# A chunked long convolution on one core: a new order of work on four engines

## The chip, the cores and the metric

The kernel runs on one core of a Trainium2 chip. The metric is the device time of one execution in microseconds; lower is better. A second figure, the span, is the time from the first to the last instruction in the profiled execution.

## What is computed

```python
def _get_kernel(log_dt, C, log_A_real, A_imag, length):
    Cc = C[..., 0] + 1j * C[..., 1]
    dt = jnp.exp(log_dt)
    A = -jnp.exp(log_A_real) + 1j * A_imag
    dtA = A * dt[:, None]
    P = dtA[:, :, None] * jnp.arange(length, dtype=jnp.float32)
    Cs = Cc * (jnp.exp(dtA) - 1.0) / A
    K = 2.0 * jnp.einsum('hn,hnl->hl', Cs, jnp.exp(P)).real
    return K
mask = (jnp.arange(Lq) < length[:, None]).astype(u.dtype)
u_m = u * mask[:, None, :]
kernel = _get_kernel(log_dt, C, log_A_real, A_imag, Lq)
y = causal_convolution(u_m, kernel)      # written with rfft and irfft of 2 * Lq points
y = y + u_m * D[:, None]
x = x + y * mask[:, None, :]
```

x is 128 batches x 128 channels x 2048 positions in float32; each channel has 64 complex modes. Each of the 128 channels is convolved, for all batches, with its own kernel of 2048 taps.

## The kernel before, in words

Each channel's row of 2048 positions is cut into eight chunks of 256. Within a chunk the convolution is a Toeplitz product (`first_block`, `second_block`, L875 to L881, together a "direct product"). What earlier chunks contribute goes through a state of 128 numbers (64 complex modes) for each batch: a projection of each chunk onto the modes (`projection`, L887), a decay from chunk to chunk, and a readout (`state_product`, L883). Every product is made in three passes of float32r with high and low halves of both operands, so each operand is split: ScalarE copies the high half (L516, L521, L564), VectorE or GpSimd subtracts it for the low half (L715, L719, L723, L440).

The work runs in 129 steps, k = -1 to 127, each with four positions d = 0 to 3. Step k makes chunks 4 to 7 of channel k (called old) and chunks 0 to 3 of channel k+1 (called new) side by side; both halves share one PSUM bank `ps_y[d % 2]`, and VectorE's masked copy (L808) writes them into x in place. In the same step the input of channel k+2 is transposed in four groups (`input_group`, L868, L872) into `ps_split`, its first four chunks are projected into `ps_new`, and chunks 4 to 6 of channel k+1 are projected into `ps_old`. For channel k+3 GpSimd makes the powers of the decay and the readout table (`matrices`, L405; outer products L291, sums L295, skip term L416), and TensorE turns them (`matrices_group`, L859, L864, L865) into `ps_split` as well: five groups a step through two banks. Steps are unrolled by four (u = 0 to 3) in a loop of 31 rounds; the tables for a round (angles, sines, magnitudes, gains) are made in the round before, in five pieces (`table_pieces`, L244) and one block on GpSimd (`tables`, L395).

The state of a chunk goes round three engines: VectorE scales it and adds the projection (L795), ScalarE rotates it in two halves (L555), GpSimd adds the two (L435); then ScalarE and GpSimd split it (L564, L440) for `state_product`.

The order is written by hand for each engine; queues run in order, and waits on counting semaphores tie them. In position d TensorE makes the old direct product, (at d = 0) input groups 0 and 1, (at d = 3) the matrices' turn, the new direct product, input group or projections, then the state products (L931 to L965). SyncE's queue (L347 to L364) holds, per step: the load of x for channel k+3, which waits for the store of channel k-1 out of the same buffer; a store of the kernel row, which waits for the low half of the matrices; the store of channel k, which waits for its last output; and two loads that read that kernel row back as a Toeplitz matrix.

The few lines that set the wait that is spoken of most:

```python
if d == 3 and exists(k, 3):
    matrices_group(k + 3, (u + 3) % UNROLL, group_no(k, 4), group_no(pk, 4) % 2)
if not final(k):
    ins = direct(d, False)
...
eng.wait_ge(q_split, h + 1)
eng.wait_ge(splits, t + 1)
```

## Time and profile before

| what | value |
|---|---|
| median of 3 runs | 1787.17 us (1783.9 to 1787.62) |
| the profiled execution, its own time | 1788.03 us |
| its span | 1786.3 us |
| DMA | 306.60 MB, mean 172 GB/s |
| mean granted TensorE clock | 0.999 of full speed (2.4 GHz) |

The span is 1.7 us shorter than the time of the same execution; what is said of the trace is measured against 1788.03. In the rows below, PE is TensorE's matmul, PEld its weight load, DVE VectorE, ACT ScalarE, POOL GpSimd, SP SyncE. A timeline merges like instructions; "x3" counts them, and a bracket gives the idle time before and what ended it. A line of a group ends with the busy time, the mean of one in ns, the idle time before and who ended it.

### The profile page before, as it was taken

The page shows a single profiled execution, that of the slowest core. Times are in us where ns is not written, and L with a number is a line of the kernel's source. Part 1 is how long each engine was busy: PE and PEld are TensorE (multiplying, and loading weights), DVE is VectorE, ACT ScalarE, POOL GpSimd, SP SyncE. Part 2 cuts the span into 40 slices and gives each one's busy share as a digit, 9 for nine tenths or more (in the row PEclk, how much of TensorE's full clock was granted, in tenths as well). Part 3 has the DMA queues.
Part 4 walks back from the last instruction along what each step waited for, and adds up shares of the span by engine and source line. Part 5 has one row for each costly group of instructions (what it writes and reads, how often), then busy time and mean ns, then how long its engine had stood idle before and what let it go on. Part 6 is the DMA issues. An engine that isn't in the chain of part 4 may idle for free.

```text
span 1786.3 us, 48909 instructions
## 1 busy us (share of the span) xinstructions
PE 1642.6 (92%) x12804; PEld 1573.5 (88%) x12804; DVE 1274.6 (71%) x3351; ACT 1365.2 (76%) x3605; POOL 1388.5 (78%) x2947
## 2 busy tenths in 40 slices
PE   3999999999999999999999999999999999999998
PEld 2889898888898898988988988988989889889888
DVE  6677776777776777767777767777677777677775
ACT  3777777778777777777777777777777777777776
POOL 4787787787788777878877887778788778878775
PEclk9999999999999999999999999999999999999999
DMA  2355555565455444545544554445455445545554
GB/s 88 117 183 167 179 175 176 179 174 176 167 185 181 170 173 177 184 162 185 177 174 161 189 186 161 182 171 182 161 186 184 165 167 185 183 161 185 171 180 155
DMA packets 81186, 306.60 MB, mean 172 GB/s; under 512 B 10897, under 2 KB 48402, under 8 KB 48530
## 3 DMA queue, kind: packets, MB, share of 16 engines
q1 hardware_dynamic: 81170, 306.42, 50.6%
q8 instruction: 6, 0.10, 0.0%
q14 instruction: 10, 0.08, 0.0%
HBM read 167.90 MB, written 138.48 MB: 172 GB/s over the span
## 4 chain that ended last, share of the span: by engine, by line
PE 24%; issue 21%; DVE 20%; POOL 15%; ACT 14%; DVEq 2%; DMA 2%; POOLq 1%; ACTq 1%; SPq 0%
PE ps_y L846 14%; POOL state_f L435 5%; ACT state_rotated L555 5%; DVE state_scaled L795 4%; PE ps_split L872 4%; DVE readout L723 4%; POOL state L440 4%; PE ps_old L846 2%; DVE u1lo L715 2%; ACT toeplitz_proj_k L516 2%; POOL readout_f L295 2%; POOL prod L291 2%; PE ps_new L846 2%; DVE u2lo L715 2%; DVE red L610 2%
## 5 line engine op out<-in xcount | busy, mean ns | idle before, releaser
L555 ACT ACTIVATE state_rotated<-state_f,lam 64x128 f32<-64x128 f32 x1536 | 614.6, 400 | 39.2
L435 POOL TENSOR_TENSOR state_f<-state_scaled,state_rotated 128x128 f32<-128x128 f32 x768 | 350.4, 471 | 242.8 <-DVE state_scaled L795 211.8
L440 POOL TENSOR_TENSOR state<-state_f,state 128x128 fp32r<-128x128 f32 x896 | 428.6, 497 | 104.4 <-ACT state L564 104.4
L846 PE MATMUL ps_y<-readout,state 128*128 128x256 f32 x2688 | 422.2, 288 | 1.7 <-POOL state L440 1.6
L564 ACT ACTIVATE state<-state_f 128x128 fp32r<-128x128 f32 x896 | 248.0, 306 | 202.4 <-POOL state_f L435 191.2
L846 PEld LDWEIGHTS ps_y<-readout,state 128*128 128x128 f32 x2688 | 371.1, 190 | 12.4 <-POOL state L440 2.2
L808 DVE COPY_PREDICATED x<-mask,ps_y 128x512 f32<-128x512 uint8 x508 | 373.6, 735 | 9.8 <-issue 3.5
L872 PE MATMUL ps_split<-ident,x 128*128 128x128 f32 x2048 | 312.6, 281 | 19.2 <-DVE toeplitz_proj_k L715 12.5
L872 PEld LDWEIGHTS ps_split<-ident,x 128*128 128x128 f32 x2048 | 218.6, 142 | 36.2 <-DVE toeplitz_proj_k L715 29.7
L846 PE MATMUL ps_y<-toeplitz_proj_k,u0hi 128*128 128x256 f32 (+1 forms) x1024 | 183.8, 272 | 0.8 <-DMA toeplitz_proj_k<-k_pad 0.8
L846 PE MATMUL ps_y<-toeplitz_proj_k,u3hi 128*128 128x256 f32 (+1 forms) x1024 | 183.4, 271 | 0.0
L846 PE MATMUL ps_y<-toeplitz_proj_k,u2hi 128*128 128x256 f32 (+1 forms) x1024 | 183.0, 271 | 0.0
L846 PE MATMUL ps_y<-toeplitz_proj_k,u1hi 128*128 128x256 f32 (+1 forms) x1024 | 182.6, 271 | 0.0
L715 DVE TENSOR_TENSOR toeplitz_proj_k<-ps_split,toeplitz_proj_k 128x512 fp32r<-128x512 f32 x128 | 88.5, 691 | 114.9 <-ACT toeplitz_proj_k L516 114.9
L291 POOL TENSOR_TENSOR prod<-xg_tab,y_tab 128x272 f32<-128x272 f32 x254 | 161.3, 659 | 1.1 <-DVE xg_tab L284 1.1
L715 DVE TENSOR_TENSOR u3lo<-ps_split,u3hi 128x512 fp32r<-128x512 f32 x128 | 85.5, 689 | 106.5 <-ACT u3hi L516 106.5
L846 PEld LDWEIGHTS ps_y<-toeplitz_proj_k,u0hi 128*128 128x128 f32 x1024 | 158.4, 191 | 1.2 <-issue 1.2
L291 POOL TENSOR_TENSOR prod<-x_tab,y_tab 128x256 f32<-128x256 f32 x254 | 154.4, 630 | 6.0 <-DVE toeplitz_proj_k L715 3.2
L846 PEld LDWEIGHTS ps_y<-toeplitz_proj_k,u1hi 128*128 128x128 f32 x1024 | 157.4, 190 | 0.0
L846 PEld LDWEIGHTS ps_y<-toeplitz_proj_k,u2hi 128*128 128x128 f32 x1024 | 157.3, 190 | 0.0
L846 PEld LDWEIGHTS ps_y<-toeplitz_proj_k,u3hi 128*128 128x128 f32 x1024 | 157.0, 189 | 0.0
L864 PE MATMUL ps_split<-ident,powers 128*128 128x128 f32 x256 | 56.0, 301 | 107.8 <-DVE readout L723 103.2
(172 smaller groups left out, 3696.9 us busy)
## 6 DMA issues: line engine op xcount, KB each, us to landing
x<-in_x SPq DMA_DIRECT2D x128, 1024.0 KB, 5.4
out<-x SPq DMA_DIRECT2D x127, 1024.0 KB, 4.4
toeplitz_proj_k<-k_pad SPq DMA_DIRECT2D x256, 128.0 KB, 4.1
k_pad<-toeplitz_proj_k SPq DMA_DIRECT2D x128, 32.0 KB, 2.0
out<-x SPq DMA_DIRECT2D x1, 640.0 KB, 4.6
out<-x SPq DMA_DIRECT2D x3, 128.0 KB, 2.2
c_in<-in_L_cond_C SPq DMA_DIRECT2D x1, 64.0 KB
k_pad<-zero SPq DMA_DIRECT2D x1, 64.0 KB, 11.4
```

The lines of the kernel that those rows point to most:

```text
L291: eng.tensor_tensor(products[i][:, 0:n * AR].rearrange("p (a r) -> p a r", r=AR), hi_b[i], lo_b[i], ALU.mult).then_inc(step_done, 1)
L435: eng.tensor_tensor(SF[:, p, :], Tr[:, p, :], Zr[:, p, :], ALU.add).then_inc(s_next, 1)
L440: eng.tensor_tensor(S[:, p, 1, :], SF[:, p, :], S[:, p, 0, :].bitcast(F32), ALU.subtract).then_inc(s_split, 1)
L555: eng.activation(Zr[half, p, :], SF[other, src, :], ACT.Copy, scale=lam[other, r, 1:2]).then_inc(rotated, 1)
L564: eng.activation(S[:, place(d, old), 0, :], SF[:, place(d, old), :], ACT.Copy).then_inc(s_hi, 1)
L715: eng.tensor_tensor(dst, ps_split[b][:, :], hi.bitcast(F32), ALU.subtract).then_inc(splits, 1)
L723: eng.tensor_tensor(Q[:, r, 1, 0:NQ], Qf[:, r % 2, 0:NQ], Q[:, r, 0, 0:NQ].bitcast(F32), ALU.subtract).then_inc(q_split, 1)
L795: eng.scalar_tensor_tensor(Tr[:, p, :], SF[:, src, :], lam[:, r, 0:1], projected[:, P * d:P * (d + 1)], ALU.mult, ALU.add).then_inc(scaled, 1)
L808: ins = eng.copy_predicated(both_, mask[:, kd, :, :], bank[:, :].rearrange("p (h n) -> p h n", h=2))
L846: ins = eng.matmul(dst, lhs[i == 2], rhs[i == 1], start=first and i == 0, stop=i == 2, skip_group_check=True)
L864: eng.transpose(ps_split[b][:, P * j:P * (j + 1)], Wf[:, r % 2, P * j:P * (j + 1)], ident[:, :])
L872: ins = eng.transpose(ps_split[b][:, P * j:P * (j + 1)], x_all[:, r, P * J:P * (J + 1)], ident[:, :])
```

## The change

No matmul is added or removed. On the four compute engines the order inside a step is written out anew:

- TensorE: input groups 0 and 1 first; state products of a chunk come after direct products of the next one, the matrices' turn after input group 3, the `ps_old` projection near the end of the step.
- PSUM: the matrices' turn gets a bank of its own, `ps_mat`; `ps_old` has one bank where it had two. Input groups alternate the two `ps_split` banks.
- GpSimd: the readout of channel k+3 is made at the head of the step, its powers in the later half of the step before; old and new states have semaphores of their own. The tables for the next round are staged in `tab_next` in small pieces and copied to `tab` in one instruction.
- ScalarE and VectorE: their parts follow the same order; table operations are spread over the steps of a round.
- SyncE's code is unchanged.

The core of the diff, in this order: the buffers, the shared parts, GpSimd, ScalarE, VectorE, TensorE. Removed lines are kept for the buffers only.

```diff
-        trig_y = [sb(f"trig_y{i}", [P, UNROLL, AR]) for i in range(2)]
-        trig_x = [sb(f"trig_x{i}", [P, UNROLL, AA]) for i in range(2)]
-        Y = [sb(f"y_tab{i}", [P, UNROLL, AR]) for i in range(2)]
-        X = [sb(f"x_tab{i}", [P, UNROLL, AA]) for i in range(2)]
-        XG = [sb(f"xg_tab{i}", [P, UNROLL, AA]) for i in range(2)]
+        trig = sb("trig", [P, 2, UNROLL, NK])
+        tab = sb("tab", [P, 2, UNROLL, NK + AA])
+        tab_next = sb("tab_next", [P, 2, UNROLL, NK + AA])
+        Y = [tab[:, i, :, 0:AR] for i in range(2)]
+        X = [tab[:, i, :, AR:NK] for i in range(2)]
+        live_waited = sb("live_waited", [P, 1])
+        XG = [tab[:, i, :, NK:NK + AA] for i in range(2)]
...
+        ps_mat = ctx.enter_context(nc.psum_tensor("ps_mat", [P, 512], F32))
         ps_new = [ctx.enter_context(nc.psum_tensor(f"ps_new{i}", [P, 512], F32)) for i in range(2)]
-        ps_old = [ctx.enter_context(nc.psum_tensor(f"ps_old{i}", [P, 512], F32)) for i in range(2)]
+        ps_old = ctx.enter_context(nc.psum_tensor("ps_old", [P, 512], F32))
...
+        def products(eng, dst, i):
+            return eng.tensor_tensor(dst[:, i, :, 0:NK], trig[:, i, :, :], mag[:, :, :], ALU.mult)
...
+            def stage_products(quad, i):
+                if i == 0:
+                    eng.wait_ge(tables_live, quad)
+                    eng.wait_ge(trig_ready, quad * 7 + 7)
+                    eng.wait_ge(mag_ready, quad + 1)
+                products(eng, tab_next, i).then_inc(staged, 1)
...
+            def next_tables(quad):
+                eng.wait_ge(staged, quad * TABLE_STEPS)
                 eng.wait_ge(lam_ready, quad * 4 + (LAM_FIRST - 4))
+                eng.tensor_tensor(live_waited[:, :], half_pi[:, :], half_pi[:, :], ALU.add)
+                eng.tensor_copy(tab[:, :, :, :], tab_next[:, :, :, :]).then_inc(tables_live, 1)
...
+            def powers_product(h, r, quad, i):
+                if i == 0:
+                    eng.wait_ge(tables_live, quad + 1)
+                outer(eng, prod, i, X, r, AA - 1).then_inc(gen_step, 1)
+            def powers_sum(h, r):
+                eng.wait_ge(gen_step, h * 6 - 4)
+                outer_sum(eng, prod, backward(r), AA - 1).then_inc(gen_step, 1)
...
+                def readout_part(i):
+                    if exists(k, 3):
+                        if i < 2:
+                            readout_product(k + 3, r3, quad3, i)
+                        elif i == 2:
+                            readout_sum(k + 3, r3)
+                        else:
+                            readout_skip(k + 3, r3)
+                def powers_part(i):
+                    if exists(k, 4):
+                        if i == 0:
+                            eng.wait_ge(splits, PROLOGUE_GROUPS.index((True, 1)) + (SPLIT_CREDIT + 1) if first(k)
+                                        else group_no(k - 1, 4) + (SPLIT_CREDIT + 1))
+                        if i < 2:
+                            powers_product(k + 4, u, quad4, i)
+                        else:
+                            powers_sum(k + 4, u)
+                def old_sum(d):
+                    if has(k, d, True):
+                        p = place(d, True)
+                        eng.wait_ge(old_scaled, old_no(k, d) + 1)
+                        eng.wait_ge(old_rotated, old_no(k, d) * 2 + 2)
+                        eng.tensor_tensor(SF[:, p, :], Tr[:, p, :], Zr[:, p, :], ALU.add).then_inc(old_next, 1)
...
+                def old_lo(d):
+                    if has(k, d, True):
+                        p = place(d, True)
+                        eng.wait_ge(old_hi, old_no(k, d) + 1)
+                        eng.tensor_tensor(S[:, p, 1, :], SF[:, p, :], S[:, p, 0, :].bitcast(F32), ALU.subtract).then_inc(old_split, 1)
...
+                def tables(d):
+                    if q is not None:
+                        s = 4 * u + d
+                        if s == 0:
+                            arguments(q + 2)
+                        if s in (11, 12):
+                            stage_products(q + 2, s - 11)
+                        if s in (13, 14):
+                            for j in range(2):
+                                stage_gains(q + 2, 2 * (s - 13) + j)
+                        if s == 15:
+                            for i in range(2):
+                                stage_readout(q + 2, i)
...
+                    eng.wait_ge(splits, PROLOGUE_GROUPS.index((True, 0)) + (SPLIT_CREDIT + 1))
+                    for i in range(2):
+                        powers_product(2, 2, 0, i)
+                    powers_sum(2, 2)
+                readout_part(0)
+                tables(0)
+                readout_part(1)
+                old_sum(0)
+                readout_part(2)
+                new_lo(0)
+                readout_part(3)
+                new_sum(1)
+                old_lo(0)
+                old_sum(1)
+                tables(1)
                 if u == 0 and q is not None:
+                    next_tables(q + 1)
+                new_sum(2)
+                new_lo(1)
+                powers_part(0)
+                old_lo(1)
+                old_sum(2)
+                tables(2)
+                new_lo(2)
+                new_sum(3)
+                old_lo(2)
+                powers_part(1)
+                powers_part(2)
+                tables(3)
+                new_lo(3)
+                if first(k):
+                    for i in range(2):
+                        stage_products(1, i)
+                    for j in range(4):
+                        stage_gains(1, j)
+                    for i in range(2):
+                        stage_readout(1, i)
...
+                def tables(d):
+                    if q is not None:
+                        s = 4 * u + d
+                        if s == 2:
+                            magnitude_argument(q + 2)
+                        if s == 7:
+                            angle_magnitude(q + 2)
+                        if s in (8, 9):
+                            sines(s - 8)
+                        if s in (9, 10):
+                            cosines(q + 2, s - 9)
+                    elif first(k):
+                        if d == 1:
+                            magnitude_argument(1)
...
+                old_rotation(0)
+                tables(0)
+                input_hi(0)
+                input_hi(1)
+                new_state_hi(0)
+                new_rotation(1)
+                tables(1)
+                old_state_hi(0)
+                old_rotation(1)
+                readout_hi()
+                new_rotation(2)
+                new_state_hi(1)
+                tables(2)
+                old_state_hi(1)
+                input_hi(2)
+                old_rotation(2)
+                new_state_hi(2)
+                new_rotation(3)
+                old_state_hi(2)
+                input_hi(3)
+                matrices_hi()
+                new_state_hi(3)
+                tables(3)
...
+            def reduction(done, i):
+                if i == 0:
+                    eng.wait_ge(args_ready, done * 2 + 2)
+                else:
+                    eng.wait_ge(tab_step, done * 8 + i)
+                ins = reduce_angle(i, ang[:, :, :], turns[:, :, :], turns_r[:, :, :], [r[:, :, :] for r in red])
+                ins.then_inc(angles_reduced if i == 5 else tab_step, 1)
...
+                def next_decays(rows):
+                    if u == 3 and q is not None:
+                        eng.wait_ge(tables_live, q + 2)
+                        decay_scalars(rows)
+                def tables(d):
+                    if q is not None:
+                        s = 4 * u + d
+                        if 1 <= s <= 6:
+                            reduction(q + 2, s - 1)
+                        if 7 <= s <= 10:
+                            magnitudes(q + 2, s - 7)
...
+                next_decays(slice(0, UNROLL - 1))
+                first_state()
+                old_scale(0)
+                tables(0)
+                new_scale(1)
+                input_lo(0)
+                input_lo(1)
+                output(0)
+                old_scale(1)
+                new_scale(2)
+                kernel_lo()
+                old_scale(2)
+                readout_lo()
+                output(1)
+                new_scale(3)
+                if u == 3 and q is not None:
+                    eng.wait_ge(old_next, old_no(k, 2) + 1)
+                next_decays(slice(UNROLL - 1, UNROLL))
+                tables(1)
+                tables(2)
+                input_lo(2)
+                output(2)
+                input_lo(3)
+                matrices_lo()
+                tables(3)
+                output(3)
...
+            def matrices_group(h, r, t, free):
                 eng.wait_ge(q_split, h + 1)
+                if free is not None:
+                    eng.wait_ge(splits, free)
                 for j in range(2):
+                    eng.transpose(ps_mat[:, P * j:P * (j + 1)], Wf[:, r % 2, P * j:P * (j + 1)], ident[:, :])
+                eng.matmul(ps_mat[:, CH:2 * CH], ones[:, :], QK[:, r % 2, :], start=True, stop=True,
                            skip_group_check=True).then_inc(transposed, 1)
...
+            def input_group(g, r, free):
+                eng.wait_ge(splits, free)
                 for j in range(4):
                     J = 4 * g + j
+                    ins = eng.transpose(ps_split[g % 2][:, P * j:P * (j + 1)], x_all[:, r, P * J:P * (J + 1)], ident[:, :])
                 ins.then_inc(transposed, 1)
...
+                def old_direct(d):
+                    if first(k):
+                        return
+                    eng.wait_ge(y_out, y_no(k, d) + 1)
+                    dst = ps_y[d % 2][:, 0:CH]
+                    first_block(dst, u, 4 + d, True)
+                    second_block(dst, u, 4 + d)
+                def new_direct(d):
+                    if final(k):
+                        return
+                    if first(k):
+                        eng.wait_ge(y_out, y_no(k, d) + 1)
+                    if d == 0:
+                        eng.wait_ge(splits, (PRO_GROUPS if first(k) else group_no(k - 1, 3) + 1) + SPLIT_CREDIT)
+                        eng.wait_ge(t_loaded[new_r], 32 if first(k) else (quad + (u == 3)) * 32 + 32)
+                    dst = ps_y[d % 2][:, CH:2 * CH]
+                    first_block(dst, new_r, d, first(k))
+                    ins = second_block(dst, new_r, d)
...
+                def old_from_state(d):
+                    if first(k):
+                        return
+                    if d == 0:
+                        eng.wait_ge(new_split, new_state_no(k - 1, 3) + 1)
+                    else:
+                        eng.wait_ge(old_split, old_no(k, d - 1) + 1)
+                    ins = state_product(ps_y[d % 2][:, 0:CH], place(d - 1, True) if d > 0 else place(3, False), u)
+                    if d == 0 or final(k):
+                        ins.then_inc(y_ready, 1)
+                def new_from_state(d):
+                    if final(k):
+                        return
+                    eng.wait_ge(new_split, new_state_no(k, d - 1) + 1)
+                    state_product(ps_y[d % 2][:, CH:2 * CH], place(d - 1, False), new_r).then_inc(y_ready, 1)
...
+                        r = (u + 2) % UNROLL
+                        if g == 0:
+                            eng.wait_ge(x_loaded[r], 16 if first(k) else (quad + (u >= 2)) * 16 + 16)
+                        input_group(g, r, group_no(k, g) + (SPLIT_CREDIT - 1 if g >= 2 else SPLIT_CREDIT - 2))
+                def matrices():
+                    if exists(k, 3):
+                        t = group_no(k, 4)
+                        matrices_group(k + 3, (u + 3) % UNROLL, t, t - 4 + SPLIT_CREDIT)
+                def project_new():
+                    if exists(k, 2):
                         eng.wait_ge(splits, group_no(k, 1) + (SPLIT_CREDIT + 1))
                         if not first(k):
+                            eng.wait_ge(new_scaled, new_no(k - 1, 3) + 1)
                         projection(ps_new[u % 2], (u + 2) % UNROLL, 0, 4).then_inc(new_projected, 1)
+                def project_old():
+                    if not final(k):
+                        if not first(k):
+                            eng.wait_ge(old_scaled, old_no(k, 2) + 1)
+                        projection(ps_old, new_r, 4, 3).then_inc(old_projected, 1)
...
+                inputs(0)
+                inputs(1)
+                old_direct(0)
+                new_direct(0)
+                old_from_state(0)
+                old_direct(1)
+                new_direct(1)
+                inputs(2)
+                project_new()
+                old_from_state(1)
+                new_from_state(1)
+                old_direct(2)
+                new_direct(2)
+                inputs(3)
+                matrices()
+                old_direct(3)
+                old_from_state(2)
+                new_from_state(2)
+                new_direct(3)
+                project_old()
+                old_from_state(3)
+                new_from_state(3)
```

## Rows read from the trace of the kernel before

**Rows 1.** The page, part 1: busy time of each engine, share of the span, instructions

```profile
PE 1642.6 (92%) x12804; PEld 1573.5 (88%) x12804; DVE 1274.6 (71%) x3351; ACT 1365.2 (76%) x3605; POOL 1388.5 (78%) x2947
```

**Rows 2.** Timeline of PE, the first `ps_old` projection and the last but one: start, length

```profile
42.62 0.52 PE L846 MATMUL ps_old<-u0hi,toeplitz_proj_k 128*128 128x384 f32 x1
...
1757.74 0.39 PE L846 MATMUL ps_old<-u2hi,toeplitz_proj_k 128*128 128x384 f32 x1
```

**Rows 3.** The waits, whole span: us in total, times, longest

```profile
PE ps_split L864 <- DVE readout L723: 103.2, 108, 9.7
```

**Rows 4.** Line L872, what its engine sat idle for: us, times

```profile
  DVE toeplitz_proj_k L715: 42.2, 125
...
  DMA x<-in_x: 2.4, 5
```

**Rows 5.** The chain of waits, 936 to 952 us: start, length

```profile
936.85 0.43 PE ps_split L864 x2
...
949.10 0.41 ACT readout L521
...
949.97 0.59 DVE readout L723
...
950.68 0.43 PE ps_split L864 x2
```

**Rows 6.** Timeline of PE, 939 to 949 us: start, length

```profile
939.28 1.06 PE L872 MATMUL ps_split<-ident,x 128*128 128x128 f32 x8
940.10 0.48 PE L846 MATMUL ps_y<-toeplitz_proj_k,u2hi 128*128 128x256 f32 x2
...
940.83 0.39 PE L846 MATMUL ps_old<-u2hi,toeplitz_proj_k 128*128 128x384 f32 x1
...
941.94 0.52 PE L846 MATMUL ps_y<-readout,state 128*128 128x256 f32 x3
942.30 0.40 PE L846 MATMUL ps_y<-toeplitz_proj_k,u1hi 128*128 128x256 f32 x2
...
942.94 0.45 PE L846 MATMUL ps_y<-toeplitz_proj_k,u2hi 128*128 128x256 f32 x2
...
946.54 0.48 PE L846 MATMUL ps_new<-u3hi,toeplitz_proj_k 128*128 128x512 f32 x1
...
948.72 0.40 PE L846 MATMUL ps_y<-toeplitz_proj_k,u1hi 128*128 128x256 f32 x2
```

**Rows 7.** Groups of instructions by line and form, whole span

```profile
L555 ACT ACTIVATE state_rotated<-state_f,lam 64x128 f32<-64x128 f32 x1536 | 614.6, 400 | 39.2
...
L435 POOL TENSOR_TENSOR state_f<-state_scaled,state_rotated 128x128 f32<-128x128 f32 x768 | 350.4, 471 | 242.8 <-DVE state_scaled L795 211.8 <-ACT state_rotated L555 24.2
...
L808 DVE COPY_PREDICATED x<-mask,ps_y 128x512 f32<-128x512 uint8 x508 | 373.6, 735 | 9.8 <-issue 3.5
...
L795 DVE SCALAR_TENSOR_TENSOR state_scaled<-state_f,lam,ps_new 128x128 f32<-128x128 f32 x384 | 130.1, 339 | 1.9 <-POOL state_f L435 1.9
...
L715 DVE TENSOR_TENSOR u2lo<-ps_split,u2hi 128x512 fp32r<-128x512 f32 x128 | 85.1, 685 | 80.9 <-ACT u2hi L516 80.9
```

**Rows 8.** Timeline of POOL, products at the start and in the steady state

```profile
22.77 1.62 POOL L291 TENSOR_TENSOR prod<-x_tab,y_tab 128x256 f32<-128x256 f32 x2 [2.81 <-DVE x_tab L267]
...
942.02 1.21 POOL L291 TENSOR_TENSOR prod<-x_tab,y_tab 128x256 f32<-128x256 f32 x2
```

**Rows 9.** Timeline of SP's queue, 939 to 946 us: store, then x load

```profile
940.12 0.37 SPq L359 DMA_DIRECT2D out<-x  x1
...
944.68 0.35 SPq L351 DMA_DIRECT2D x<-in_x  x1
```

**Rows 10.** Line L351 (x load), issues from 50 to 500 us

```profile
DMA to landing us min/median/max: 5.1/6.5/8.1
```

**Rows 11.** Line L351 (x load), issues from 500 to 1750 us

```profile
DMA to landing us min/median/max: 5.0/5.3/6.6
```

**Rows 12.** Timeline of PE, the matrices' turn of the first step

```profile
50.98 0.41 PE L864 MATMUL ps_split<-ident,powers 128*128 128x128 f32 x2 [1.90 <-issue]
```

558 lines of the change are left out of this document (253 added, 305 removed).

## The prediction

> **What bounds the kernel now.** I read the busy times first [rows 1]: TensorE is busy for 92% of the 1786.3 us span, the others for 71 to 78%. So its queue is the one to follow, but the ends of its matmuls are modelled, so I take lost time from starts. Each step has one projection into `ps_old`; the first and the last but one start at 42.62 and 1757.74 us [rows 2], with 126 periods between them: 13.612 us each.
>
> What TensorE waits for shows in the waits: the matrices' turn (L864) stands 103.2 us in 108 waits for the split of the readout (L723) [rows 3]; the input transposes (L872) stand 42.2 us in 125 waits for a `ps_split` bank and 2.4 us in five for an x load [rows 4]. The chain of waits [rows 5] shows how the first comes about: ScalarE writes the readout's high part at 949.10, VectorE its low part at 949.97, and 0.12 us after that TensorE goes on at 950.68. GpSimd makes the readout in the same step that needs it, between state sums, so it is always late.
>
> How long is a step without waits? From matrices' turn to matrices' turn it is 950.68 − 936.85 = 13.83 us [rows 5]. In it, TensorE shows one wait: the direct product begun at 948.72 would have ended 0.64 us on (as 942.30 to 942.94 does), at 949.36, and the turn began at 950.68 [rows 5, 6]. Lost 1.32, left **12.51 us**. That is the floor of TensorE's step in either kernel, since the change keeps every matmul.
>
> **The change part by part.**
>
> *TensorE's order.* With the pieces of rows 6 (two input groups 0.82, a direct product 0.73 behind transposes and 0.64 otherwise, `ps_old` projection 1.11, one state product 0.36, `ps_new` projection 2.18 − 2 × 0.36 = 1.46; transposes of the matrices 0.43 [rows 5]) the new order puts, from the step's start: first state product at 2.2, input group 2 at 3.9, `ps_new` projection at 4.3, state products of chunk 1 at 5.8, group 3 at 7.8, matrices at 8.2, state products of chunk 2 at 9.3, `ps_old` projection at 10.7, state products of chunk 3 at 11.8, end 12.5. The question is only whether every wait ends before that. I lay the other queues beside it, a handoff at 0.12 [rows 5].
>
> *VectorE* starts the step when the last product of the step before has gone out: about 0.2 into the step for drain and handoff, plus 0.74 for the masked copy [rows 7], so 0.95. First state and two scalings at 0.34 [rows 7] bring it to 2.0, one table operation in some steps (132 elements, take 0.5) to 2.5, two low parts at 0.69 [rows 7] to 3.2 and 3.85. Group 2 wants the first at 3.9, the `ps_new` projection the second at 4.3: **0.45 us to spare**, the least on the chip. Output 0 goes to 4.6 (its bank is wanted at 6.5), the readout's low part ends near 6.0. Output 2 can't start before 10.2; the low parts of group 3 and the matrices follow it, to 12.3, before output 3. One wait is added: in each fourth step VectorE waits for the third old sum (GpSimd, near 8.0) before it rewrites the last decay. Behind it stand table pieces, a low part that is wanted a step later, and output 2, whose product comes at 10.2, so it costs nothing; it would if that sum came 2 us late.
>
> *GpSimd.* Its readout products now run ahead into the slack at the step's end; from the first old sum at 1.6 it goes sum 0.47 [rows 7], readout sum (272 elements; at most two of these sums, take 0.8), low part 0.5, skip (one element, at most 0.3), new sum, low part: `old` state 0 is split at 4.6 and wanted at 5.8. Chunk 1's states are split near 6.4 and 7.5 (wanted 9.3), chunk 2's near 8.5 and 9.5 (wanted 11.8). The readout is complete at 3.7 instead of near the middle of the step, its splits on ScalarE and VectorE end at 6.0, and the matrices want them at 8.2: the 103.2 us go, with 2.2 us to spare. The powers, two products at 0.61 [rows 8] and a sum, are now made for the step after and fill 9.5 to 11.5 with the last low part.
>
> *ScalarE.* Rotations at 0.40 [rows 7], twelve a step; all its work is 1365.2 / 129 = 10.6 us a step [rows 1], and it ends near 9.7, since its last input is ready when the matrices' turn is.
>
> *Own bank for the matrices, one bank for `ps_old`.* Input groups alternate two banks by themselves, and each waits for a low part one step or two groups back: the 42.2 us go. The single `ps_old` is rewritten at 10.7 and was last read by VectorE near 5.5, so it costs nothing; if that reader came 5 us late, TensorE would wait there.
>
> *Tables in pieces.* Per four channels GpSimd loses four products of 64 or 68 elements (at most 4 × 0.47 = 1.9), gains two of 132 (0.94), a copy of 400 elements and a one-element add (0.3 at most). No row has such a copy: by elements from a sum of 128 (0.47) it is 1.5, by the slope from there to a 256-element product (0.61) 0.75; I take 1.2, nearer the sum, which is the likelier kin. In all between +0.1 (cheap copy, dear products) and +2.7 (dear copy, products at nothing); I take +1.0 [rows 7, 8]. That is 0.25 a step on 1388.5 / 129 = 10.8 [rows 1]: 11.0 of 12.5, so GpSimd is the next resource. VectorE and ScalarE do the same table operations, split over steps, in their slack. The new semaphores count old and new states apart; TensorE has as many waits as before, at no cost.
>
> *SP.* Its code stays, but what it feeds has moved: input groups 0 and 1 stand first in TensorE's queue now, with all products behind them. Output 3 ends 0.95 into a step, the store is issued 0.2 later, the x load 4.56 after that (944.68 − 940.12) [rows 9], landing L later: at 5.7 + L. With L = 5.3, the median after 500 us [rows 11], that is 11.0 against 12.5, hidden. The 33 loads before have median 6.5 and reach 8.1 [rows 10]: those over 6.8 stall TensorE. I take 13 of them at 0.5 us, **+7**; bounds 0 and 33 × 0.8 = 26. The Toeplitz load has two steps' time as before. The matrices' store now follows a low part that comes before output 3, as before.
>
> *Start.* In the first step GpSimd stages eight table pieces (at most 8 × 0.47 = 3.8) ahead of step 0's sums, of which 1.2 us are slack; against that the first step's own stall of 1.90 [rows 12] goes: **+1**, between −2 and +4.
>
> Sum: 1788.0 of the profiled execution − 126 × (13.612 − 12.51) = 138.9, + 7 + 1 = 1657.1. The median of the runs shown is 0.9 us below the profiled one, so **1656 us**. Alone, this case ranges from 1641 (no x stall, quick start) to 1680.
>
> **The rivals.**
>
> *The x load sets the step.* If more stores and loads in less time make every landing as slow as the slow ones, say 7.3 (midway between 6.5 and 8.1 [rows 10]), the step is 5.7 + 7.3 = 13.0 and the time 1788 − 126 × 0.6 = 1712. For it: the same bytes have to go in 7% less time, and there are five waits already [rows 4]. Against it: 92 of 125 loads land in 5.3 [rows 11].
>
> *The wait only moves.* The readout comes early, but one of the 0.45 to 1.2 us margins above is gone, because a VectorE queue that holds outputs between state scalings makes the next link late. Half of the gain left: 1788 − 126 × 0.55 = 1719. If all of it moves, the change doesn't do what it says, and the time stays at 1787. Against it: no margin is negative in the walk.
>
> *GpSimd becomes the bound, slower than before.* At the start, while VectorE made its own products from two SBUF tables, two GpSimd products took 1.62 us; in the steady state they take 1.21 [rows 8], so the two engines hinder each other by a factor of 1.34. A denser VectorE beside GpSimd all the time would make its step 11.0 × 1.34 = 14.7 us and the time 1788 + 126 × 1.1 = 1927; it is slower than now from 13.6, a lengthening by 24%. Against it: VectorE's outputs, low parts of inputs and scalings read one operand from PSUM [rows 7]; only its readout parts (0.59 [rows 5] and a shorter one) and some table operations read two from SBUF, 1 to 2 us of 12.5, so I expect GpSimd longer by 0.3 to 0.7, within its 1.5.
> The Trainium skill (GPSIMD Engine Reference, Key points) names that sharing: GpSimd shares its SBUF interfaces with VectorE and contends with VectorE instructions in a two-port mode or with two SBUF inputs. By that rule the trace agrees, with 1.62 against 1.21.
>
> **How the numbers follow.** Forecast 0.70, x load 0.12, wait moved in part 0.08, no change 0.02, GpSimd 0.08. The range leaves out GpSimd, no change and half of the middling cases, some 0.2: from 1638, a little under the forecast's best, to 1712. Faster 0.70 + 0.12 + 0.08 = 0.90, same 0.02, slower 0.08; "same" is within 0.2%, about what the three runs shown (1783.9 to 1787.62) can tell from no change.
>
> **What would show it.** Right: `ps_old` projections 12.5 us apart in the steady state; no wait of the matrices' turn for the readout and none of input groups for a low part; a few waits for x before 500 us and none after; GpSimd near 88% busy with its idle time ahead of the first old sum. Wrong: a steady period above 12.8 us; TensorE waiting for a state split (the wait moved), for x throughout (landing over 6.8), or GpSimd without idle time and with sums well over 0.47 us.

## The result and the profile after

The kernel after takes 1655.62 us (median of 4 runs, 1654.84 to 1656.15), beside 1787.28 us for the kernel before in the same comparison: a ratio of 0.9267, with an interval of 0.9251 to 0.9283. The forecast was 1656.0. The profiled execution has a span of 1653.1 us, 133.2 below that of before.

Part 1 of the page of after, the busy times, answers to [rows 1]:

```profile
PE 1612.1 (98%) x12804; PEld 1571.3 (95%) x12804; DVE 1288.3 (78%) x3349; ACT 1350.1 (82%) x3605; POOL 1383.8 (84%) x2955
```

Part 4, the chain that ended last, by engine, in before and then (next fence) in after:

```profile
PE 24%; issue 21%; DVE 20%; POOL 15%; ACT 14%; DVEq 2%; DMA 2%; POOLq 1%; ACTq 1%; SPq 0%
```

```profile
PE 86%; DMA 4%; DVE 4%; issue 3%; ACT 1%; POOL 1%; SPq 0%; POOLq 0%; DVEq 0%; ACTq 0%
```

Only the shares rose: the busy times are those of before within 2%, and the chain now runs through TensorE for 86% of the span, where it ran through it for 24%. The timeline of PE, first `ps_old` projection and last but one, answers to [rows 2]:

```profile
50.01 0.39 PE L1064 MATMUL ps_old<-u0hi,toeplitz_proj_k 128*128 128x384 f32 x1
...
1632.37 0.39 PE L1064 MATMUL ps_old<-u2hi,toeplitz_proj_k 128*128 128x384 f32 x1
```

(1632.37 − 50.01) / 126 = 12.558 us a step, 1.054 less than before. Of the difference in span 126 × 1.054 = 132.8 lies here; that the projection stands later in its step shifts 7 us from the end to the start.

The waits of after (us in total, times, longest) answer to [rows 3, 4]:

```profile
DVE x L989 <- issue: 232.1, 333, 1.9
...
PE ps_mat L1083 <- DVE readout L886: 12.3, 2, 9.6
...
PE ps_y L1064 <- POOL state L499: 4.8, 4, 3.3
...
PE ps_split L1091 <- DMA x<-in_x: 2.2, 5, 1.3
```

The matrices' turn waits twice for the readout, both before the steps begin; before has these two as well, 12.4 of its 103.2 us. No wait of input groups for the low part of the matrices is left, and x is waited for in five places. VectorE's output copy, which hardly waited before [rows 7], now waits 232.1 us. Its row names nobody ("issue"), but each of the 333 copies starts 0.05 us after the end of one of TensorE's state products, so it is TensorE that it waits for: the slack has changed sides.

The timeline of one step (896.55 to 909.05 us, u = 3, in which GpSimd also stages seven table pieces) shows the margins: start, length.

```profile
896.55 1.04 PE L1091 MATMUL ps_split<-ident,x 128*128 128x128 f32 x8
...
898.49 1.28 DVE L878 TENSOR_TENSOR u1lo<-ps_split,u1hi 128x512 fp32r<-128x512 f32 x2
...
899.91 0.47 POOL L505 TENSOR_TENSOR state<-state_f,state 128x128 fp32r<-128x128 f32 x1
...
900.49 0.62 PE L1091 MATMUL ps_split<-ident,x 128*128 128x128 f32 x4
...
900.89 0.46 POOL L499 TENSOR_TENSOR state<-state_f,state 128x128 fp32r<-128x128 f32 x1
...
902.34 0.43 DVE L886 TENSOR_TENSOR readout<-readout_f,readout 128x257 fp32r<-128x257 f32 x1
902.34 0.88 PE L1064 MATMUL ps_y<-readout,state 128*128 128x256 f32 x6
...
904.84 0.38 PE L1083 MATMUL ps_mat<-ident,powers 128*128 128x128 f32 x2
...
906.24 0.46 POOL L499 TENSOR_TENSOR state<-state_f,state 128x128 fp32r<-128x128 f32 x1
...
908.33 0.87 PE L1064 MATMUL ps_y<-readout,state 128*128 128x256 f32 x6
```

Old state 0 is split at 901.35 and used at 902.34; the readout's low part ends at 902.77 and is wanted at 904.84; old state 2 is split at 906.70 and used at 908.33. These three are 1 to 2 us early, and TensorE doesn't stop in this step.

### The profile page after: what moved, and what is told of

The parts are those of the page before. It is cut to its first block, busy times and chain, and to the rows that moved or that the text cites. A ratio compares the mean times of both kernels' runs of the same rounds, so it can differ in the third digit from the quotient of the medians.

```text
span 1653.1 us, 47828 instructions
## 1 busy us (share of the span) xinstructions
PE 1612.1 (98%) x12804; PEld 1571.3 (95%) x12804; DVE 1288.3 (78%) x3349; ACT 1350.1 (82%) x3605; POOL 1383.8 (84%) x2955
## 4 chain that ended last, share of the span: by engine, by line
PE 86%; DMA 4%; DVE 4%; issue 3%; ACT 1%; POOL 1%; SPq 0%; POOLq 0%; DVEq 0%; ACTq 0%
PE ps_y L1064 54%; PE ps_split L1091 12%; PE ps_new L1064 10%; PE ps_old L1064 7%; DMA x<-in_x 2%; PE ps_mat L1083 2%; DMA out<-x 1%; PE ps_mat L1084 1%; ACT state_rotated L649 1%; DVE u1lo L878 0%; POOL prod L273 0%; DVE x L989 0%; DVE toeplitz_proj_k L878 0%; POOL state_f L486 0%; ACT state L687 0%
## 5 line engine op out<-in xcount | busy, mean ns | idle before, releaser
L989 DVE COPY_PREDICATED x<-mask,ps_y 128x512 f32<-128x512 uint8 x508 | 374.3, 737 | 232.3 <-issue 232.1
L1064 PE MATMUL ps_y<-readout,state 128*128 128x256 f32 x2688 | 417.1, 286 | 4.8 <-POOL state L499 4.8
L1064 PEld LDWEIGHTS ps_y<-readout,state 128*128 128x128 f32 x2688 | 370.4, 189 | 15.8 <-POOL state L499 5.7
L273 POOL TENSOR_TENSOR prod<-tab 128x256 f32<-128x256 f32 x508 | 324.7, 645 | 7.7 <-DVE tab L258 3.4
L1091 PE MATMUL ps_split<-ident,x 128*128 128x128 f32 x2048 | 296.0, 278 | 7.0 <-POOL u0lo L447 3.6
L486 POOL TENSOR_TENSOR state_f<-state_scaled,state_rotated 128x128 f32<-128x128 f32 x384 | 178.8, 466 | 123.8 <-DVE state_scaled L961 86.2
L493 POOL TENSOR_TENSOR state_f<-state_scaled,state_rotated 128x128 f32<-128x128 f32 x384 | 189.3, 493 | 102.1 <-ACT state_rotated L649 94.3
L505 POOL TENSOR_TENSOR state<-state_f,state 128x128 fp32r<-128x128 f32 x512 | 238.0, 465 | 7.3 <-ACT state L687 7.3
L1091 PEld LDWEIGHTS ps_split<-ident,x 128*128 128x128 f32 x2048 | 224.4, 142 | 9.9 <-POOL u0lo L447 4.4
L1064 PE MATMUL ps_y<-toeplitz_proj_k,u0hi 128*128 128x256 f32 (+1 forms) x1024 | 187.5, 275 | 1.6 <-DMA toeplitz_proj_k<-k_pad 1.6
L499 POOL TENSOR_TENSOR state<-state_f,state 128x128 fp32r<-128x128 f32 x384 | 176.6, 460 | 1.8 <-ACT state L676 1.8
L687 ACT ACTIVATE state<-state_f 128x128 fp32r<-128x128 f32 x512 | 159.7, 312 | 16.1 <-DVE state_f L951 9.5
L974 DVE SCALAR_TENSOR_TENSOR state_scaled<-state_f,lam,ps_new 128x128 f32<-128x128 f32 x384 | 126.9, 331 | 22.2 <-POOL state_f L493 22.0
L1064 PE MATMUL ps_y<-toeplitz_proj_k,u0lo 128*128 128x256 f32 (+1 forms) x512 | 143.0, 279 | 0.0
```

The source lines that it names most:

```text
L273: return eng.tensor_tensor(products_[i][:, 0:n * AR].rearrange("p (a r) -> p a r", r=AR), hi[i][:, r, 0:n].unsqueeze(2).broadcast_to([P, n ...
L486: eng.tensor_tensor(SF[:, p, :], Tr[:, p, :], Zr[:, p, :], ALU.add).then_inc(old_next, 1)
L493: eng.tensor_tensor(SF[:, p, :], Tr[:, p, :], Zr[:, p, :], ALU.add).then_inc(new_next, 1)
L499: eng.tensor_tensor(S[:, p, 1, :], SF[:, p, :], S[:, p, 0, :].bitcast(F32), ALU.subtract).then_inc(old_split, 1)
L505: eng.tensor_tensor(S[:, p, 1, :], SF[:, p, :], S[:, p, 0, :].bitcast(F32), ALU.subtract).then_inc(new_split, 1)
L687: eng.activation(S[:, p, 0, :], SF[:, p, :], ACT.Copy).then_inc(new_hi, 1)
```

## The experiments

Twelve kernels, in three groups, each group beside the kernel before. Ratios are to before; a difference from after is (ratio − 0.9267) × 1787 us, unless it is named otherwise.

**b_early: the readout earlier in the old order.**

```diff
                     generated = matrices(k + 3, (u + 3) % UNROLL, quad)
+                    for _ in range(2):
+                        next(generated)
```

> The kernel before, with one thing changed: GpSimd makes the two products and the sum of the powers at the head of the step, ahead of the first state sum, so that the readout comes about 2 us earlier in its queue. Theory (the late readout sets the step of the kernel before): the 103.2 us that the matrices' turn waits for the readout fall below 15 us and the time falls by 75 to 105 us; the 42.2 us of input transposes waiting for a bank stay. Rival (the wait only moves): GpSimd's first state sum is now late by 2 us, TensorE waits about as long at its state products, and the time stays within 20 us.

Measured: 1852.03 us, ratio 1.0356 (1.0326 to 1.0386), 64 us slower. Its waits:

```profile
ACT state L566 <- POOL state_f L435: 319.4, 290, 3.1
...
PE ps_split L866 <- DVE readout L725: 86.3, 65, 9.7
...
PE ps_y L848 <- POOL state L440: 49.2, 45, 1.5
```

The theory fails, and the rival was too mild. The readout is still waited for, in every other step, and TensorE waits for state splits besides; ScalarE's wait for state sums, 191.2 us in before, is 319.4. Made at this place of the old order, the readout comes sooner at the cost of the states. Why that costs more than it gives isn't settled.

**b_bank: the new banks in the old order.**

```diff
-        ps_old = [ctx.enter_context(nc.psum_tensor(f"ps_old{i}", [P, 512], F32)) for i in range(2)]
+        ps_old = ctx.enter_context(nc.psum_tensor("ps_old", [P, 512], F32))
+        ps_mat = ctx.enter_context(nc.psum_tensor("ps_mat", [P, 512], F32))
...
-                    if d == 0 and not final(k):
+                    if d == 3 and not final(k):
...
+                        projection(ps_old, (u + 1) % UNROLL, 4, 3).then_inc(old_projected, 1)
```

> The kernel before, with the banks of the kernel after: the matrices' turn has a bank of its own, input groups alternate two banks by themselves, and ps_old has one bank, its projection moved to the step's end (position 3). Theory (the waits for the bank and for the readout lie one after the other on the step, and each counts): the 42.2 us go and the time falls by 35 to 70 us, with the 103.2 us for the readout as before. Rival (the readout ends last, so nothing ahead of it counts): the wait for the readout grows by what the bank gives, to about 145 us, and the time stays within 15 us.

Measured: 1808.77 us, ratio 1.0114 (1.0085 to 1.0144), 20 us slower. Its waits, then (next fence) the input transposes of before by engine:

```profile
PE ps_mat L867 <- DVE readout L725: 145.2, 127, 9.8
```

```profile
L872 PE MATMUL ps_split<-ident,x 128*128 128x128 f32 x2048 | 312.6, 281 | 19.2 <-DVE toeplitz_proj_k L715 12.5
L872 PEld LDWEIGHTS ps_split<-ident,x 128*128 128x128 f32 x2048 | 218.6, 142 | 36.2 <-DVE toeplitz_proj_k L715 29.7
```

The rival's number came, 103.2 + 42.2 = 145.4 expected and 145.2 shown, but partly by chance. The 42.2 us of [rows 4] add up two rows, 12.5 us of matmuls and 29.7 of weight loads, and the matmuls' waits lie at the same times as the weight loads': what the matmuls wait for a bank is 12.5 us. That wait is gone, and the wait for the readout has grown by 42.0. The rest of the growth is a span 19.6 us longer and matmuls that are busy for 10.7 us less (1631.9 for 1642.6 [rows 1]). So these banks gain nothing in the old order, as the rival has it. But the edit also moves the projection: which of the two costs the 20 us, and what the bank alone would do there, isn't told apart.

**b_cut: less matmul work in the old order.** The same edit serves a_cut below (the third pass is left out, and `projection` hands the passes on to `product`).

```diff
-                        projection(ps_new[u % 2], (u + 2) % UNROLL, 0, 4).then_inc(new_projected, 1)
+                        projection(ps_new[u % 2], (u + 2) % UNROLL, 0, 4, range(2)).then_inc(new_projected, 1)
```

> The kernel before without the third pass of the projection into ps_new (two matmuls of 512 columns a step, about 0.47 us of TensorE), so its output lacks a small term. Theory (the readout sets the step): TensorE is at the matrices' turn earlier and waits there longer, so the time falls by 15 us at most. Rival (TensorE's matmuls set the step already): it falls by 126 times 0.47, about 55 to 60 us.

Measured: 1792.16 us, ratio 1.002 (1.0009 to 1.0031): 46 us of TensorE's busy time less [rows 1: 1642.6, here 1596.0], and no gain. Its waits:

```profile
PE ps_split L864 <- DVE readout L723: 161.0, 127, 9.8
```

The wait grew by 57.8 us from [rows 3], which is what was cut by the starts of the matmuls (126 × 0.46). So TensorE's matmuls don't set the step of before; the wait for the readout takes up what they leave, as the theory says.

**a_cut: the same cut in the new order.**

> The kernel after without the same two matmuls. Theory (TensorE's matmuls set its step, and GpSimd is next, full only in each fourth step): 40 to 60 us below 1655.6. Rival (GpSimd or another queue is level with TensorE throughout): less than 15 us below, with TensorE waiting for state splits in every step.

Measured: 1645.28 us, ratio 0.92 (0.9145 to 0.9255), some 12 us below after: the rival's time, but not its way. From the `ps_old` starts, three steps of four fell by 0.4 to 0.46 us, as the theory has it, to 12.0, 12.0 and 12.1; the step with u = 0 rose from 12.43 or 12.62 to between 13.4 and 15.8 in all but one of the steady steps. There the waits name the readout again (two of the 31, 12.3 us, lie before the steps):

```profile
PE ps_mat L1083 <- DVE readout L886: 40.8, 31, 9.6
```

Line L886 of the same kernel (min, median, longest ns):

```profile
L886 DVE TENSOR_TENSOR readout<-readout_f,readout x128: 418/426/3175, 30.1 to 1610.8; 128x257 fp32r<-128x257 f32 x128
```

The trace shows why that step grew. Of its 30 steady instances 18 have a low part of 2.35 us and are 13.4 to 13.5 us long; eleven have one of 3.17 us and are 14.3 us or longer; in the one that is left it took 0.51 us, and that step is 12.24 us long. So TensorE is the bound of after in three steps of four, and would be near it in the fourth but for VectorE's low part of the readout, which is held up there (see a_copy and the last section). The theory left that out; with 12.24 us in all 30 steps nearly 50 us more would have gone, an estimate from these periods.

**a_peorder: TensorE's old order under the other engines' new one.**

```diff
+                old_direct(0)
                 inputs(0)
                 inputs(1)
-                old_direct(0)
                 new_direct(0)
...
                 inputs(2)
-                project_new()
                 old_from_state(1)
                 new_from_state(1)
                 old_direct(2)
                 new_direct(2)
                 inputs(3)
-                matrices()
-                old_direct(3)
+                project_new()
                 old_from_state(2)
                 new_from_state(2)
+                old_direct(3)
+                matrices()
                 new_direct(3)
```

> The kernel after with TensorE's order of the kernel before (old direct product, input groups 0 and 1, new direct product at position 0; state products right behind input group 2 and the ps_new projection of their own chunk, the matrices' turn between the direct products of chunk 3); the other three engines, the banks and the place of the ps_old projection stay as after. Theory (GpSimd's new order, readout at the head and powers a step ahead, carries the gain): state 1 is wanted 4.4 us into the step and is split at 3.9, state 2 at 8.4 against 8.1, so the time stays within 15 us of 1655.6. Rival (the later state products carry it, as the title has it): TensorE waits for state splits and the time rises by 60 to 130 us.

Measured: 1699.57 us, ratio 0.9516 (0.9489 to 0.9544), 44 us above after, between the theory's and the rival's range. Its waits:

```profile
PEld ps_y L1064 <- POOL state L499: 70.9, 189, 4.9
...
PE ps_y L1064 <- POOL state L499: 26.6, 66, 4.7
```

TensorE waits for old states, as the rival has it, but for a third of the gain only. My "split at 3.9" had read the new state's low part (L505, at 899.91) for the old one's (L499): that ends 901.35 − 896.55 = 4.80 into the step, and wanted at 4.4 it is 0.5 late with its handoff. Measured are steps of 12.6 to 13.06, 0.2 to 0.6 longer.

**a_late: the powers not a step ahead.**

```diff
-                            powers_product(k + 4, u, quad4, i)
+                            powers_product(k + 3, r3, quad3, i)
...
+                for i in range(3):
+                    powers_part(i)
                 readout_part(0)
```

> The kernel after with the powers made in the step that turns them, at its head ahead of the readout products, in place of a step ahead. By the trace of after the first old sum then comes about 1.3 us later, at 3.9 us into the step, its split at 5.1 against 5.8 wanted, the readout's low part at 7.5 against 8.3. Theory (the margins of the new TensorE order bear that): 0 to 30 us above 1655.6. Rival (the run-ahead of the powers is what the gain rests on): 80 to 130 us above, with TensorE waiting for the readout or for state splits in all steps.

Measured: 1660.75 us, ratio 0.9299 (0.9269 to 0.9329), some 5 us above after; the two intervals overlap. The theory holds: the run-ahead of the powers is worth about 5 us, by the ends of the intervals 14 at most. That the margins of the new order cover the rest is the reading; it was not measured apart.

**a_bank: the matrices' turn back in the shared banks.**

```diff
-                        matrices_group(k + 3, (u + 3) % UNROLL, t, t - 4 + SPLIT_CREDIT)
+                        matrices_group(k + 3, (u + 3) % UNROLL, t, t - 1 + SPLIT_CREDIT, turned(k, u, q, 4))
...
+        def turned(k, u, q, g):
+            return ps_split[group_no(k if q is None else u, g) % 2]
```

> The kernel after with the matrices' turn back in the two ps_split banks, five groups a step alternating. Theory (in the new order the shared bank would cost): the turn stands 8.25 us into the step and the low part of input group 2, out of whose bank it would go, ends 9.2 to 9.9 us into it, so TensorE waits 0.9 to 1.2 us a step there and the time rises by 100 to 150 us. Rival (the own bank is only a convenience): it rises by less than 20 us.

Measured: 1759.22 us, ratio 0.9851 (0.9822 to 0.9879), 104 us above after; the steps are 13.16 to 13.48 long (medians by u). Its waits, for one of the four channels' buffers (the others have 24.8, 21.1 and 16.9 us):

```profile
PE ps_split L1086 <- DVE u0lo L881: 21.5, 31, 0.7
```

The theory holds, 0.83 us a step for 0.9 to 1.2 expected. In the new order the own bank, which gained nothing in the old one (b_bank), carries most of the gain.

**a_tables: the pieces in one block.** The table pieces stand ahead of the copy at u = 0, and none in the first step.

```diff
                 if u == 0 and q is not None:
+                    for i in range(2):
+                        stage_products(q + 1, i)
+                    for j in range(4):
+                        stage_gains(q + 1, j)
+                    for i in range(2):
+                        stage_readout(q + 1, i)
                     next_tables(q + 1)
```

> The kernel after with the eight staged table pieces (two products, four gains, two readout sums, 2.4 to 2.7 us together) in one block in the step that copies them, ahead of the copy and of the new sum of chunk 2, and none in the first step. Theory (small pieces keep state sums on time): the sums of chunk 2 come 2.5 us later in that step, with 1.3 us to spare, so TensorE waits 1 to 2 us in each fourth step, 30 to 60 us in all, less 5 us at the start. Rival (GpSimd has room for it anyway): within 10 us of 1655.6.

Measured: 1682.81 us, ratio 0.9423 (0.9395 to 0.945), 28 us above after; the step with u = 0 takes 13.55 us, the others 12.45 to 12.50 as in after. Its waits:

```profile
PE ps_y L1055 <- POOL state L499: 30.3, 34, 2.3
```

The theory holds, at the low end: 31 × 1.0 us, less what the first period gave back (15.62 for 17.42).

**a_again, a_copy, a_start, a_best.** Here five runs each, so that 0.2% can be told. a_again is the kernel after.

> The kernel after, unchanged, as the mark for the three kernels beside it: 1655.6 us, within 1 us.

Measured: 1653.61 us (1652.18 to 1654.02), ratio 0.9261 (0.9249 to 0.9274).

a_copy moves GpSimd's table copy:

```diff
-                if u == 0 and q is not None:
-                    next_tables(q + 1)
                 new_sum(2)
                 new_lo(1)
+                if u == 0 and q is not None:
+                    next_tables(q + 1)
                 powers_part(0)
```

> The kernel after with GpSimd's copy of the tables one new sum and one low part later (behind the low part of new chunk 1, ahead of the powers' first product), so that it comes about 0.9 us later in its step, when VectorE has left the readout's low part. Theory (the low part takes 2.35 us only because it starts during the copy): it takes 0.42 to 0.7 us in all steps, the periods of 12.62 become 12.43, and 20 times 0.19, about 4 us, go. Rival (any instruction of VectorE beside GpSimd's copy is held up): another instruction of VectorE, such as the output copy of chunk 1, takes 2 us and more in that step, and the time stays within 1.5 us or rises.

Measured: 1652.6 us (1651.79 to 1654.85), ratio 0.926 (0.9248 to 0.9273): no difference that can be told. Line L886 in a_copy, then (next fence) in a_again:

```profile
L886 DVE TENSOR_TENSOR readout<-readout_f,readout x128: 417/420/747, 30.8 to 1613.6; 128x257 fp32r<-128x257 f32 x128
```

```profile
L886 DVE TENSOR_TENSOR readout<-readout_f,readout x128: 417/422/2351, 30.2 to 1614.2; 128x257 fp32r<-128x257 f32 x128
```

The stretch to 2.35 us is gone, no other instruction of VectorE is lengthened beside the copy, and of the 31 periods at u = 0 behind the first all but two are under 12.6 us: without the copy beside it the low part isn't held up. But starting in the copy isn't enough to hold it: in a_again 25 low parts start 0.28 us into the copy, and 22 of them take 0.51 us. And the gain of 4 us was counted on the 20 stretched steps in the profile of after; in that of a_again only three low parts are stretched, so 3 × 0.19 = 0.6 us was there to win.

a_start moves the first step's table work into idle time (VectorE's part, ScalarE's, in `first_tables`, and GpSimd's; the lines taken out elsewhere are left out here):

```diff
+                if first(k):
+                    for i in range(6):
+                        reduction(1, i)
+                    for part in range(4):
+                        magnitudes(1, part)
                 next_decays(slice(0, UNROLL - 1))
                 first_state()
...
                 input_hi(1)
+                first_tables()
                 new_state_hi(0)
...
                 old_sum(1)
+                if first(k):
+                    for i in range(2):
+                        stage_products(1, i)
```

> The kernel after with the first step's table work moved into idle time at its head: VectorE's reductions and magnitudes ahead of the first state (it idles 4.3 us there), ScalarE's tanh, sines and cosines behind the high part of input group 1 (idle 5.6 us), and GpSimd's two staged products behind the new sum of chunk 1 in place of the step's end. Theory (the stall of 3.25 us in step 0 comes from the staging, and the half clock behind it from the stall): the first period falls from 17.42 to 12.5 to 13.5 us and the time by 4 to 5 us. Rival (the clock's fall or another wait takes its place, such as ScalarE's sines in front of the first state's split): less than 1.5 us.

Measured: 1648.21 us (1645.52 to 1649.15), ratio 0.9229 (0.9216 to 0.9241), 5.4 below a_again. The first period is 12.59 us for 17.42, and what is left of the stall in the timeline of PE is

```profile
56.46 0.98 PE L1064 MATMUL ps_y<-readout,state 128*128 128x256 f32 x6 [0.23 <-POOL state L499]
```

The theory holds.

a_best makes both edits.

> Both of the last two edits together. Theory: the two gains add up, 7 to 9 us below the kernel after. Rival: one of them is hidden behind the other, 4 to 5 us.

Measured: 1645.6 us (1644.93 to 1646.62), ratio 0.9219 (0.9206 to 0.9231), 8.0 below a_again. It beats both kernels. That its gain is more than the 5.4 and the 1.0 us measured apart fits a_start's profile, in which 13 steps were stretched: 13 × 0.19 = 2.5 us on top of 5.4.

## Why the prediction came out

**The bound.** TensorE's step without waits was put at 12.51 us from two rows of before; the steady periods are 12.43 or 12.62 (u = 0), 12.45, 12.46 and 12.50, 12.46 on average without the stretch. The term of −138.9 was mostly this. b_cut shows that TensorE's matmuls did not set the old step, a_cut that they set three of four new ones.

**Two terms that were one.** The prediction let the 103.2 us and the 42.2 us go each on its own. The forecast's sum was right, since it went by starts, but the account was not. Of the 103.2 us 12.4 lie before the steps and are still there in after (12.3). The 42.2 us count one wait on two rows; the matmuls waited for 12.5 (b_bank). And in the old order the new banks gained nothing, while in the new order the bank alone is worth 104 us (a_bank). The undone parts cost 104 (bank), 44 (TensorE's order), 28 (tables) and 5 (powers), together 181 for a gain of 132, and the two parts put into the old kernel alone made it slower. So they don't add up; that each holds open the margin that another uses is the likely reason. The new orders of ScalarE and VectorE, the single `ps_old` bank and the separate semaphores were not undone by themselves.

**GpSimd.** Its busy time was put at 11.0 a step, 88%; it is 84%. The table copy was taken at 1.2 us, between bounds of 0.75 and 1.5. Line L406 of after (min, median, longest ns) shows 0.51, below the lower bound:

```profile
L406 POOL COPY tab<-tab_next x31: 512/514/523, 61.6 to 1564.5; 128x400 f32<-128x400 f32 x31
```

The row of a sum over two operands was no kin of a copy of one. The error is 31 × 0.7 us of GpSimd's time, off the path.

**The margins.** Old state 0 was put at 4.6 us into the step and wanted at 5.8; it is split at 4.80 and used at 5.79; the readout's spare time of 2.2 us is 904.84 − 902.77 = 2.1. VectorE's two low parts, called the least margin with 0.45 us, have 900.49 − 899.17 = 1.3 for the first (from 898.49 on, 0.68 long; the walk had put it 0.6 later). The least was one that the walk had not named: the readout's low part, then output 1, then the old direct product of chunk 3, which is late by 0.19 us in the stretched steps (in the one shown in the last section output 1 ends at 867.63 and the product starts at 867.69).

**The x load.** Taken at +7 us with 13 stalls of 0.5. By the prediction's own measure, the starts, x lengthens seven periods of after by 3.4 us together, and thirteen of a_again, the same kernel, by 6.3 (the idle time of the matmuls alone shows 2.2 us in five waits and 3.3 in seven). The mechanism was right; the size was twice too large for the one execution and near for the other. That no wait for x comes after 500 us was wrong: after has one at 1084 us. The early loads landed sooner than those of before. Line L334, issues from 50 to 500 us and then (next fence) to 1640 us, answers to [rows 10, 11]:

```profile
DMA to landing us min/median/max: 5.1/5.9/7.5
```

```profile
DMA to landing us min/median/max: 5.0/5.3/6.9
```

**The start.** Taken at +1 (−2 to +4); a_start shows 5.4 us, so this term was too small. The staging was counted as work, 3.8 us less slack, but not what it waits for: it starts only when VectorE has made the magnitudes, and then TensorE stalls, and after the stall runs at a granted clock of 0.50 (last section). The timeline of the first steps of after:

```profile
53.17 0.29 DVE L868 SCALAR_TENSOR_TENSOR mag<-th,th_r 128x132 f32<-128x132 f32 x1
...
53.63 0.90 POOL L258 TENSOR_TENSOR tab_next<-trig,mag 128x132 f32<-128x132 f32 x2 [2.65 <-DVE mag L868]
...
58.32 0.45 POOL L486 TENSOR_TENSOR state_f<-state_scaled,state_rotated 128x128 f32<-128x128 f32 x1
...
60.91 1.65 PE L1064 MATMUL ps_y<-readout,state 128*128 128x256 f32 x6 [3.25 <-POOL state L499]
```

**The sum.** Against steady periods of 12.46 us after loses 5.0 us in the first period, 3.4 on x and 3.9 in 19 later steps that are stretched (last section). The forecast had some 6 us more in the floor (126 × 0.05), 4 more for x, 4 less for the start, and nothing for the stretch. These errors nearly cancel; that the total came within 1 us is partly luck. The lower end of the forecast's own case was put at 1641; its bounds, no x stall and −2 at the start, give 1656 − 7 − 3 = 1646.

**The rivals.** The x load doesn't set the step. No wait moved to a split in the steady state. GpSimd beside a denser VectorE was no slower (its state sums and low parts take 0.46 us, as in [rows 7] and in the step above), so the slower side did not come; that the two engines share something shows on VectorE's side instead, below.

## What to carry to other kernels

When an engine's queue is ordered by hand, take the floor from the starts of the bounding engine (and each wait once, as weight loads and matmuls show the same one on two rows), then walk every other queue to the moment at which its result is wanted; the smallest margin may sit on an output copy and not on an input. A wait may be worth nothing alone where a longer one follows on the same loop: cut work on the engine that waits, and see whether the wait grows by as much. When parts of a change hold each other's margins open, undoing each one from the finished version tells more than adding each to the old one.

## What the hardware showed

**A low part held up beside a copy.** In 20 of 31 steps with u = 0 in the profile of after, VectorE's low part of the readout, which reads two operands from SBUF, took 2.35 us for 0.42. The timeline of one:

```profile
864.33 0.51 POOL L406 COPY tab<-tab_next 128x400 f32<-128x400 f32 x1
...
864.62 2.35 DVE L886 TENSOR_TENSOR readout<-readout_f,readout 128x257 fp32r<-128x257 f32 x1
...
864.81 0.46 POOL L493 TENSOR_TENSOR state_f<-state_scaled,state_rotated 128x128 f32<-128x128 f32 x1
...
866.90 0.73 DVE L989 COPY_PREDICATED x<-mask,ps_y 128x512 f32<-128x512 uint8 x1
```

It starts 0.29 us into GpSimd's copy and ends at 866.97, when GpSimd has gone through four more instructions at their usual length. With the copy elsewhere (a_copy) the longest is 0.75. Starting there isn't enough: 29 low parts of after start 0.28 to 0.29 us into the copy, and nine of them take 0.51 us. The Trainium skill (SBUF — State Buffer, Who interferes with whom) says that a VectorE instruction with two SBUF inputs contends with GpSimd instructions that read SBUF, and (SBUF: two separate sides) that whichever starts first holds the shared pair for its whole instruction while the other fully blocks. The trace agrees that GpSimd keeps its length and VectorE waits; but by that rule, taken for the copy alone, the wait would end 0.22 us on, and the trace has 1.9 us. There the measurement decides. What holds VectorE beyond the copy, and why some low parts that start at the same place aren't held, stays open.

**Half the clock after a stall.** After TensorE's idle 3.25 us in step 0 its granted clock is 0.50, the lower of its two levels (1.2 GHz), for 3.3 us, as the windows of after show (us, busy time and count by engine, granted clock, DMA share, GB/s):

```profile
60.90:64.20 3.30, 3.29 (x15) 3.29 (x16) 3.29 (x5) 3.15 (x10) 3.30 (x8) 0.50 0.14 60
64.30:70.00 5.70, 5.70 (x48) 5.70 (x48) 4.97 (x12) 3.12 (x9) 4.49 (x9) 1.00 0.00 0
```

So a stall of 3.25 us cost about 3.3 × 0.5 = 1.7 us more, an estimate from these rows. With the stall at 0.23 us (a_start) the six state products behind it took 0.98 us in place of 1.65.
